# Value scratch image with window tokens as rows: eight stores per chunk in place of 32

**Profile.** How to read it: one execution, slowest core, us unless ns; L and a number is a source line. 1 busy time by engine, 2 the same in 40 slices (tenths; PEclk the granted TensorE clock), 3 DMA queues, 4 the chain that set the end, 5 groups by cost and what they waited for, 6 DMA issues and landing times. The chain is left out here.

```text
span 3837.5 us, 87368 instructions
## 1 busy us (share of the span) xinstructions
PE 3507.8 (91%) x31168; PEld 2068.1 (54%) x31168; DVE 2485.1 (65%) x2919; ACT 1835.9 (48%) x3214; POOL 1999.6 (52%) x2383
## 2 busy tenths in 40 slices
PE   5899999999997799999999997888885778899999
PEld 3455555555554455555555554555554778344444
DVE  4799999999974688989899984555552003222221
ACT  5555555555555555555555553444443220233332
POOL 4588888888895588888888884222221000000000
PEclk8899999999998799999999998888887889999999
DMA  1000000000001000000000004111115995000000
GB/s 52 15 7 11 5 11 5 11 5 11 5 13 29 11 7 11 5 8 9 5 11 5 11 7 93 49 48 39 48 43 120 205 204 163 28 33 33 33 29 21
DMA packets 251311, 140.01 MB, mean 36 GB/s; under 512 B 206016, under 2 KB 225088, under 8 KB 250176
## 3 DMA queue, kind: packets, MB, share of 16 engines
q1 hardware_dynamic: 244448, 112.66, 12.3%
q10 hardware_dynamic: 6752, 25.91, 2.7%
HBM read 104.97 MB, written 33.55 MB: 36 GB/s over the span
## 5 line engine op out<-in xcount | busy, mean ns | idle before, releaser
L454 POOL TENSOR_TENSOR p_low<-probs 128x384 bf16<-128x384 f32 x2048 | 1733.9, 870 | 336.9 <-ACT probs L349 331.3
L349 ACT ACTIVATE probs<-sT 128x512 f32<-128x512 f32 x2048 | 1112.6, 595 | 856.2 <-PE sT L205 854.7
L512 DVE TENSOR_REDUCE chunk_max<-s_max 128x1 f32<-128x1024 f32 x960 | 1168.5, 1217 | 172.3 <-PE s_max L195 165.0
L218 PE MATMUL acc<-g_sb,probs 128*128 128x129 bf16 x8192 | 873.1, 222 | 5.1 <-POOL p_low L454 4.4
L218 PEld LDWEIGHTS acc<-g_sb,probs 128*128 128x128 bf16 x8192 | 717.1, 97 | 232.4 <-issue 135.0
L220 PE MATMUL acc<-g_sb,p_low 128*128 128x65 bf16 x8192 | 833.4, 193 | 0.0
L518 DVE TENSOR_TENSOR p_low<-probs 128x256 bf16<-128x256 f32 x1024 | 768.9, 751 | 61.0 <-ACT probs L349 60.9
L204 PE MATMUL sT<-q,kh 128*128 (+1 forms) x2048 | 779.5, 381 | 0.3
L205 PE MATMUL sT<-q,kl 128*128 (+1 forms) x2048 | 778.0, 380 | 0.0
L220 PEld LDWEIGHTS acc<-g_sb,p_low 128*128 128x128 bf16 x8192 | 731.1, 98 | 11.3
L195 PE MATMUL s_max<-kh,qm_staged 64*128 64x512 bf16 x1920 | 376.0, 388 | 13.9 <-DVE chunk_max L512 13.7
(11 more groups left out here) (110 smaller groups left out, 3195.0 us busy)
## 6 DMA issues: line engine op xcount, KB each, us to landing
band<-in_taps SPq DMA_DIRECT2D x128, 320.0 KB, 6.0
conv_v_sb<-v_scratch ACTq DMA_DIRECT2D x16, 1024.0 KB, 18.1
x_ring<-in_x SPq DMA_DIRECT2D x16, 512.0 KB, 3.7
x_res<-in_x SPq DMA_DIRECT2D x32, 256.0 KB, 2.8
x_scratch<-y SPq DMA_DIRECT2D x32, 256.0 KB, 2.2
window_x_in<-x_scratch SPq DMA_DIRECT2D x16, 512.0 KB, 3.7
v_scratch<-window_vt SPq DMA_DIRECT2D x512, 16.0 KB
o_scratch<-window_o_sb ACTq DMA_DIRECT2D x16, 512.0 KB, 2.9
```

What stands on the lines that cost most here:

```text
L218: nc.tensor.matmul(out, p_high[:, u % 4, cols], g_sb[:, 2 * u + k, :], start=u == 0 and k == 0 and t % 2 == 0, stop=False, skip_group_chec ...
L349: nc.scalar.activation(probs[:, u % 4, k * GROUP:(k + 1) * GROUP], sT[:, SCORE_BANK[j]], ACT.Exp).then_inc(exped, 1)
L454: last = nc.gpsimd.tensor_tensor(p_low[:, u % 4, cols], probs[:, u % 4, cols], p_high[:, u % 4, cols], ALU.subtract)
L512: nc.vector.tensor_reduce(chunk_max[:, p:p + 1], s_max[:].rearrange("p h n -> p (h n)"), X, ALU.max).then_inc(pair_free, 1)
```

**Starting point.**

| What | Value |
|---|---|
| median of three runs | 3836.01 us |
| the profiled execution's own time | 3839.34 us |
| span of its profile, mean granted clock | 3837.5 us, 0.943 |
| PE, DVE, ACT, POOL busy | 91%, 65%, 48%, 52% |
| PE matmuls of the convolution (L1161) | 200.2 us busy, 2560 of 280 ns |
| stores `v_scratch<-window_vt` (SP queue) | 512 issues of 16 KB |
| loads `conv_v_sb<-v_scratch` (ACT queue) | 16 issues of 1024 KB, 18.1 us from issue to landing |
| loads `band<-in_taps` (SP queue) | 128 issues of 320 KB, 6.0 us from issue to landing |
| stores `o_scratch<-window_o_sb` (ACT queue) | 16 issues of 512 KB, 2.9 us from issue to landing |

**Reference program.**

```python
# layer 0: non-local attention over CH*H rows (omitted), x1 = conv1x1(o, w_out, b_out) + x
# layer 1: B=2, C=256, H=W=64, WS=8, NH=8, hd=32, nw=8, N=64
qkv = (xw @ qkv_w.T + qkv_b).reshape(-1, N, 3, NH, hd).transpose(2, 0, 3, 1, 4)
q, k, v = (qkv[0] * SCALE, qkv[1], qkv[2])
attn = softmax(q @ k.T + bias, axis=-1)                      # per window and head
out = jnp.einsum('whnm,whmd->whnd', attn, v)
v6 = v.reshape(B, nw, nw, NH, WS, WS, hd)                    # window row i, window column c, head, r, s, hd
img = v6.transpose(0, 4, 1, 5, 2, 3, 6).reshape(B, H, W, C)  # row = (r i), column = (s c)
img = depthwise_conv(img, gaze_w, 9x9, pad=4) + gaze_b
gz = img.reshape(B, WS, nw, WS, nw, C).transpose(0, 2, 4, 1, 3, 5).reshape(B * nw * nw, N, C)
out = (out + gz) @ proj_w.T + proj_b
# then a residual, a second layer norm and an MLP of 1024 hidden channels
```

**Patch.** The scratch image is declared with its rows in the order (window row `i`, token `t` = (`r s`), window column `c`), not (`r i`) by (`s c`). A store now takes all four channel quarters of a window at once: 64 KB, with the 64 tokens as its slowest dimension, in place of four of 16 KB whose slowest dimension was `r`. The load of a quarter still puts image row (`r i`) on a partition, as one run of 16 KB; its source, which was one piece of 1 MB with 64 rows in a line, now is a pattern of 8 (`r`) by 8 (`i`) runs of 16 KB. The counts that the semaphores are waited for follow.

```diff
                     sp.wait_ge(vt_ready, n * 2 + 4)
-                    rows = v_img[b].rearrange("q (r i) (s c) n -> i c r s q n", i=WS, c=WS)[bass.ds(2 * i + k, 1)]
+                    rows = v_img[b].rearrange("q (i t) c n -> i c t q n", i=WS)[bass.ds(2 * i + k, 1)]
                     for c in range(W // WS):
                         half = slice(64 * (c % 2), 64 * (c % 2) + 64)
-                        for q in range(4):
-                            sp.dma_start(rows[0, c, :, :, q], vt[half, k, c // 2, 64 * q:64 * q + 64]).then_inc(
-                                v_stored[k], 16)
+                        sp.dma_start(rows[0, c], vt[half, k, c // 2].rearrange("p (q n) -> p q n", q=4)).then_inc(
+                            v_stored[k], 16)
...
-                sp.wait_ge(v_stored[k], 16 * 32 * (TILES // 2) + 1)
+                sp.wait_ge(v_stored[k], 16 * (W // WS) * (TILES // 2) + 1)
...
-                dve.wait_ge(v_stored[k], 16 * 32 * j + 1)
+                dve.wait_ge(v_stored[k], 16 * (W // WS) * j + 1)
...
-                        act.dma_start(v_sb[64 * half:64 * half + 64, q % 2, b, at:at + W],
-                                      v_img[b, q]).then_inc(v_landed[q % 2], 16)
+                        act.dma_start(v_sb[64 * half:64 * half + 64, q % 2, b, at:at + W].rearrange("p w n -> p (w n)"),
+                                      v_img[b, q].rearrange("(i r s) c n -> r i (s c n)", i=WS, r=WS)).then_inc(
+                                          v_landed[q % 2], 16)
...
-    v_img = nc.dram_tensor("v_scratch", (B, 4, H, W, 2 * QC), F32).ap()
+    v_img = nc.dram_tensor("v_scratch", (B, 4, WS * WS * WS, WS, 2 * QC), F32).ap()
```

**Forecast.** The convolution stage was taken as bound in turns by PE and by the transfers. 3836 us before, plus 60 for slower loads in three gaps, less 3 for fewer stores, gave 3893 us, range 3829 to 3914.

**Effect.** Change in run time: +1.7%.

The changed kernel took 3900.11 us, the median of four runs (3894.82, 3898.95, 3901.28, and one at a granted clock of 0.358 that took 11653.52 us); the kernel before took 3834.69 us beside it. Without the run at the low clock the ratio is 1.0166, with a 95% interval of 1.014 to 1.0193: slower by about 64 us. The profiled execution took 3894.82 us, its span is 3893.0 us.

The account below looks back on a forecast made before the run.

Parts of the forecast that it names:

- The stores are off the path, and fewer of them save 3 us: Local attention: issuing 32 stores (21.19 us) hides in a chunk's about 33 us; only the last chunk's count, saving some 3 us.
- A load whose slowest (outermost) dimension is 8 goes to 8 of 16 engines: Convolution's value loads: source's slowest dimension falls from 64 to 8, so each is dealt to 8 of 16 DMA engines.
- Dealt to eight engines in place of sixteen, a load runs at about half the rate: Convolution's value loads: about half of 208 GB/s, so a quarter's four loads take 40 us where they took 20.
- The gaps in PE's work: Convolution: 20 us more in each of three PE gaps (first, third, fourth quarters' loads), 60 us in all.
- The second quarter's loads: Convolution: hidden so far, they may add up to 10 us; not counted in the sum.
- The strongest way to the other side: Convolution's loads keep 208 GB/s, on all engines or eight; only 3 us go, 3833 us; chance of within 0.5% was 0.35.

**Why the prediction was right, and where one step of it missed.**

The prediction was 3893 us, in a range of 3829 to 3914; the measured 3900.11 us lies in it. The kernel became slower by about 64 us where 57 were forecast.

**The cause.** The loads of the value image, which the convolution waits for, run at little more than half of their rate. Their source changed from one line of 64 rows to 8 by 8 rows, and each load now goes to eight DMA engines with eight rows each. While the first loads ran alone, the rate fell from 208 to 118 GB/s and the share of the 16 DMA engines from 97.0% to 50.7%. PE's idle time before the convolution's matmuls rose from 79.6 to 143.5 us: 63.9 us, beside about 64 us in the runs' times. With the new scratch and loads but the 32 stores of before the kernel took 3901.45 us; with the old order and stores, and only one spare row in the scratch after every eight, so that a load reads 8 by 8 rows, it took 3906.12 us. With a spare row after every four (16 by 4 rows) it took 3831.03 us, and with the rows in one line 128 KB apart 3834.10 us.

**The stores are off the path, and fewer of them save 3 us: right.** The stage ended 20.2 us after the last chunk's first store in place of 23.1 us, since the output store now comes last.

**A load whose slowest (outermost) dimension is 8 goes to 8 of 16 engines: right.** No row of before showed it; the share of 50.7%, with 8 smallest packets to a load in place of 16, does. With each load cut in two, so that its slowest dimension was 4, the share was 25.6%, and 97.0% with 64. The rule of the Trainium skill ("DMA: Bandwidth & Descriptors", on why a DMA increments its semaphore by 16) is that a transfer gets the largest number of engines, 16 at most, that divides the slowest dimension of both sides; all three shares agree with it.

**Dealt to eight engines in place of sixteen, a load runs at about half the rate: the rate came out so, but the number of engines isn't its reason, and this step missed.** With the changed kernel's loads cut in two, so that each had a slowest dimension of 4, four engines carried 110 GB/s, 27.5 GB/s each, and the kernel took 3905.44 us (one run), where a rate in proportion to the engines would give about 4040 us. With loads of 8 groups of 4 rows, each to 32 partitions, eight engines carried 213 GB/s at a share of 49.9%, and the kernel took 3839.93 us (ratio 1.001, 0.9998 to 1.0021). So eight engines suffice for this load, and eight rows to an engine are no hindrance by themselves; the two together are. The account that fits all runs, and that forecast the 213 GB/s, is this: each engine gets its rows in order, so with eight rows each, engines four apart write at the same time to partitions 32 apart, and they share what lets one of them pass. In the kernel before, sixteen engines with four rows each would share in pairs too, but over all of the 32 partitions. The Trainium skill ("SBUF — State Buffer", on door 1, the DMA port swizzle) says that partitions 32 apart lie behind the same port, and gives about 27 GB/s for a port. The measured 27.5 GB/s for each of four engines agrees with it, and so do 208 to 213 GB/s over eight ports and 105 to 118 over four at a time; the kernel with a spare row after every four read 228 GB/s, somewhat more than eight times 27. Which engine takes which rows, and that they meet at the partitions, is inferred from these rates: the profile doesn't list single engines, and no run changed the partitions alone.

**The gaps in PE's work.** Forecast were 40 us for the four loads of a channel quarter, and so 20 us more in each of three gaps. At 118 GB/s their 4.19 MB take 35.5 us. Measured were 16.1 us more at the start (26.8 to 42.9 us from the stage's start to the first matmul), 16.7 under the third quarter and 20.5 under the fourth: 53 us where 60 stood. The second quarter's loads, which PE had hidden, brought a gap of 15.3 us; the forecast allowed up to 10 for it and counted none in its sum. So the forecast was 7 us too large for three gaps together and left the fourth at nothing: 68.6 us were measured in place of 60, less 2.9 us at the end of local attention. That 57 us lie near the measured 64 is in part because these two misses have opposite signs.

**The strongest way to the other side** was that the loads keep 208 GB/s, dealt to all engines after all or carried by eight, and that the time is 3833 us. Eight engines can carry that much, as the 213 GB/s with four rows to an engine show; with the eight rows of the changed kernel they don't.

**What to carry to other kernels.**

When the order of a DRAM scratch is changed for the sake of its stores, look at what the loads' patterns become. Here the outermost dimension that remained on the DRAM side decided how many engines a load went to: all 16 with 64, 32 or 16, eight with 8, four with 4. Eight stores in place of 32 saved 3 us at the end of one stage, since in the other chunks the issue time was hidden anyway, and the loads, which were on the path, made the kernel 64 us slower all the same. Don't judge a load by the share of busy engines alone: 50% stood beside a full rate (213 GB/s at 49.9%) and beside half of it (118 GB/s at 50.7%), and 97.0% beside 208 GB/s, which is not the best that the same engines did (the next section). If the account above holds, what counts for a load to 64 partitions is how many of its engines write at one time to partitions that don't lie 32 apart.

**What the runs showed of the hardware that was not expected.**

Four DMA engines carried 110 GB/s (27.5 each), eight carried 105 to 118 GB/s or 213 GB/s according to the rows they were given, and sixteen carried 208 to 228 GB/s to the same 64 partitions at 13 to 14 each. The same sixteen carried 371 to 417 GB/s into 128 partitions, in most slices of the DMA view of the kernel before between 3200 and 3228 us.

The time to issue a transfer differed too, and not by its bytes. SyncE's store of 16 KB took 474 ns (median) with the 64 tokens as its slowest dimension; with a slowest dimension of 8 it took 621 ns, and 571 ns where the loop over the chunks was unrolled. ScalarE's load of 512 KB took 444 ns from 32 rows in one line, 636 ns from 4 by 8 rows and 659 ns from 8 by 4. For the loads of 1 MB no difference shows (618 ns from 64 rows in one line, 611 from 8 by 8). The number of engines and the number of dimensions change together in all of these, so which of the two costs the time stays open. A shorter issue didn't bring the stores out sooner: the 32 of the last chunk took 21.38 us at 474 ns and 21.19 us at 621 ns.
